# Rows of 19 small embedding tables by one-hot matmuls, with 13 gathers and four equal units, in a recommendation kernel on 8 cores

### Which function is being tuned?

```python
e = jnp.stack([tbl_0[ids[:, 0]], ..., tbl_31[ids[:, 31]]], axis=1)   # (b, 32, 16)
xk = x0 = e
for W in (W0, W1, W2):                                               # (32, hk-1, 64)
    xk = relu(einsum('bmd,bhd,mhk->bkd', x0, xk, W))
    outs.append(sum(xk, axis=2))
h = concatenate([concatenate(outs, axis=1), dense_ctx], axis=1)
h = maximum(h @ W_top1 + b_top1, 0.0)
h = maximum(h @ W_top2 + b_top2, 0.0)
y = h @ W_top3
```

### What was edited?

The fields are put in the order of their tables' sizes. The rows of the 19 smallest come from tables loaded whole, 8 or 10 rows to a partition: ScalarE squares the distance of each id to the middle of a partition's run, VectorE compares it, and TensorE multiplies the one-hot matrix by the table; VectorE then masks one row of the run and sums. The other 13 fields take one indirect DMA each for all 128 samples, straight from the ids. The samples are now four units of 512 columns, one transpose serves all, and GpSimd takes five tiles of each unit in layers 2 and 3. There are three accumulators, and `x_pool` is written first in most stages. Fourteen matmuls of zeros stand ahead of the one-hot ones.

```diff
-PARTS = ((0,), (1,), (2, 3))
+N = S * D
+H = N // 2
-RING = 10
+RING = 12
-KEPT = 3
+KEPT = 4
+WARM = 14
+ACCS = 3
...
+ROWS = 125
+RUNS = (8, 10)
+GROUPS = ((0, 0, 4), (0, 4, 4), (0, 8, 4), (0, 12, 1), (1, 0, 3), (1, 3, 3))
+IDS_PARTS = ((0, 8), (8, 5), (13, 6))
...
-    return () if layer == 1 or (layer, u) == (2, 0) else (4, 5, 6, 7)
+    return () if layer == 1 else (4, 5, 6, 7, 8)
...
+PIECES = [(1, 0, items(1, 0)), (2, 0, items(2, 0)), (1, 1, items(1, 1)), (3, 0, items(3, 0)), (2, 1, items(2, 1)),
+          (1, 2, items(1, 2)), (3, 1, items(3, 1)), (2, 2, items(2, 2)), (1, 3, items(1, 3)),
+          (3, 2, items(3, 2)[:CUT]), (2, 3, items(2, 3)), (3, 2, items(3, 2)[CUT:]), (3, 3, items(3, 3))]
...
         @block.sync
-            store(1)
...
+            sp.dma_start(ids_sb[:, :], ids).then_inc(ids_in, 16)
+            for i in range(len(IDS_PARTS)):
+                src = ids_t[part_of_ids(i)]
+                n = src.shape[0]
+                src = bass.AP(tensor=src.tensor, offset=src.offset, ap=[[0, ROWS], [1, n]])
+                sp.dma_start(ids_all[:, part_of_ids(i)], src).then_inc(ids_all_in[i], 16)
+                sp.dma_start(small_sb[:, part_of_tables(i)], small[:, part_of_tables(i)]).then_inc(small_tables_in[i], 16)
             sp.dma_start(pick_tile[:, :, :], p_tile).then_inc(picks_in, 16)
+            sp.dma_start(w_2[:, :, :], w2).then_inc(weights_in, 16)
+            sp.dma_start(w_3[:, :, :], w3).then_inc(weights_in, 16)
+            sp.wait_ge(turned, 1)
+            for u in range(1, V):
+                store(u)
...
         @block.gpsimd
-            pool.wait_ge(idx_ready, 1)
-            for v in range(V):
-                gather(v)
+            pool.wait_ge(ids_in, 16)
+            for m in range(FIRST_BIG, M):
+                nc.gpsimd.indirect_dma_start(
+                    rows[:, m * D:(m + 1) * D], None, tables[m - FIRST_BIG],
+                    bass.IndirectOffsetOnAxis(ap=ids_sb[:, m:m + 1], axis=0)).then_inc(gathered, 16)
...
         @block.vector
+            def find(i):
...
+                nc.vector.tensor_scalar(one_hot[:, part_of_ids(i)], distance[:, part_of_ids(i)], float(run * run) / 4, None,
+                                        ALU.is_lt).then_inc(one_hot_ready, 1)
+            def choose(g):
...
+                nc.vector.tensor_tensor(
+                    chosen[:, g % 2, 0:n].rearrange("p (f c d) -> p f c d", c=run, d=D),
+                    found[g][:, 0:n].rearrange("p (f c d) -> p f c d", c=run, d=D),
+                    mask[kind][:, at:at + count, :].rearrange("p f (c a) -> p f c a", a=1).to_broadcast([P, count, run, D]),
+                    ALU.mult).then_inc(chosen_ready, 1)
+                dve.wait_ge(chosen_ready, g + 1)
+                nc.vector.tensor_reduce(rows[:, m * D:(m + count) * D].rearrange("p (f d) -> p f d", d=D),
+                                        chosen[:, g % 2, 0:n].rearrange("p (f c d) -> p f d c", c=run, d=D),
+                                        axis=AX.X, op=ALU.add).then_inc(rows_ready, 1)
...
+            for g in range(len(GROUPS)):
+                choose(g)
+            dve.wait_ge(gathered, 16 * (M - FIRST_BIG))
+            dve.wait_ge(rows_ready, len(GROUPS))
+            nc.vector.transpose(xt[:, :].rearrange("p (d s) -> p d s", s=S),
+                                rows[:, :].rearrange("p (m d) -> p d m", d=D)).then_inc(turned, 1)
...
         @block.scalar
+            for i, (at, count) in enumerate(IDS_PARTS):
+                kind = at >= SMALL[0]
+                act.wait_ge(ids_all_in[i], 16)
+                nc.scalar.activation(distance[:, part_of_ids(i)], ids_all[:, part_of_ids(i)], ACT.Square,
+                                     bias=consts_sb[0:ROWS, kind:kind + 1]).then_inc(distance_ready, 1)
...
         @block.tensor
+            def look_up(g):
...
+                    last = nc.tensor.matmul(found[g][:, k * n:(k + 1) * n], one_hot[:, f * B:(f + 1) * B],
+                                            small_sb[:, start:start + n], start=True, stop=True)
...
+            pe.wait_ge(zeros_ready, 1)
+            for _ in range(WARM):
+                nc.tensor.matmul(acc[0][:, :], zeros[:, 0:P], zeros[:, :], start=True, stop=True)
+            for g in range(len(GROUPS)):
+                look_up(g)
...
```

More of the change, by code:

```diff
@@ L38, with field_of @@
 BASE_ROW = M - 1
-RING = 10
+RING = 12
 POOL_SLOTS = 3
-KEPT = 3
+KEPT = 4
+WARM = 14
+ACCS = 3
 H1, H2 = 512, 256
 H1T, H2T = H1 // P, H2 // P
-MAX_N = UNIT * max(len(parts) for parts in PARTS)
-def columns(u):
-    return UNIT * len(PARTS[u])
+SIZES = (1000, 1000, 1000, 1250, 12500, 125000, 125000, 1250, 1000, 1250, 1250, 125000, 1000, 1000, 12500, 125000,
+         12500, 125000, 125000, 12500, 1250, 1000, 125000, 1000, 1000, 12500, 1250, 1000, 12500, 1000, 1000, 1000)
+ORDER = tuple(f for size in (1000, 1250, 12500, 125000) for f in range(M) if SIZES[f] == size)
+ROWS = 125
+RUNS = (8, 10)
+SMALL = tuple(sum(n == ROWS * run for n in SIZES) for run in RUNS)
+FIRST_BIG = sum(SMALL)
+TABLE_AT = (0, SMALL[0] * RUNS[0] * D)
+TABLES = TABLE_AT[1] + SMALL[1] * RUNS[1] * D
+WHOLE = 1.5 * 2.0 ** 23
+GROUPS = ((0, 0, 4), (0, 4, 4), (0, 8, 4), (0, 12, 1), (1, 0, 3), (1, 3, 3))
+IDS_PARTS = ((0, 8), (8, 5), (13, 6))
+def field_of(kind, k):
+    return k if kind == 0 else SMALL[0] + k
 def pool_tiles(layer, u):
-    return () if layer == 1 or (layer, u) == (2, 0) else (4, 5, 6, 7)
+    return () if layer == 1 else (4, 5, 6, 7, 8)
 def steps_of(layer, u):
@@ L91 @@
 X_AT = {stage: i for i, stage in enumerate([o for o in STAGES if o[0] < 3])}
-ACC = {(1, 0): 0, (2, 0): 1, (1, 1): 0, (3, 0): 1, (2, 1): 0, (1, 2): 1, (2, 2): 1, (3, 1): 0, (3, 2): 1}
+BEGAN = list(dict.fromkeys(piece[:2] for piece in PIECES))
+ACC = {stage: n % ACCS for n, stage in enumerate(BEGAN)}
 def acc_before(stage):
-    began = list(dict.fromkeys(piece[:2] for piece in PIECES))
-    before = [o for o in began[:began.index(stage)] if ACC[o] == ACC[stage]]
-    return before[-1] if before else None
+    n = BEGAN.index(stage)
+    return BEGAN[n - ACCS] if n >= ACCS else None
 def places():
@@ L158, in build @@
     ACT = mybir.ActivationFunctionType
+    AX = mybir.AxisListType
     with ExitStack() as ctx:
@@ L168, in sem @@
             return ctx.enter_context(nc.semaphore(name))
[L170 to L178, removed]
@@ L179, in build @@
-        pick_tile = sb("pick_tile", [SPLIT * M, 1 + T, P], bf16)
[L180 to L189, removed]
@@ L190, in build @@
-        relu_out = sb("relu_out", [P, KEPT, MAX_N // 2])
+        scratch = {u: nc.dram_tensor(f"x0_scratch{u}", (COPIES * M, N), fp32, kind="Internal").ap() for u in range(1, V)}
+        ids_sb = sb("ids_sb", [P, M], i32)
+        consts_sb = sb("consts_sb", [P, 2 + RUNS[1]])
+        place = sb("place", [P, FIRST_BIG])
+        mask = [sb(f"mask{kind}", [P, SMALL[kind], RUNS[kind]]) for kind in range(2)]
+        xt = sb("xt", [P, N])
+        x0_rows = sb("x0_rows", [SPLIT * M, N])
+        first = {u: sb(f"first{u}", [P, N]) for u in range(1, V)}
@@ new lines, in build, with early @@
+        pick_tile = sb("pick_tile", [SPLIT * M, 1 + T, P], bf16)
+        spread = sb("spread", [P, 3, T * N])
+        def early(area, start, partitions, size):
+            assert start + size <= T * N
+            return spread[0:partitions, area, start:start + size]
+        ids_n = FIRST_BIG * B
+        ids_all = early(2, 0, ROWS, ids_n).bitcast(i32)
+        distance, one_hot = early(2, ids_n, ROWS, ids_n), early(2, 2 * ids_n, ROWS, ids_n)
+        small_sb = early(1, 0, ROWS, TABLES)
+        chosen = early(1, TABLES, P, 2 * N).rearrange("p (a n) -> p a n", n=N)
@@ new lines, in build @@
+        rows = early(1, TABLES + 2 * N, P, M * D)
+        prod = sb("prod", [P, RING * N])
+        prod_pool = sb("prod_pool", [P, POOL_SLOTS, N])
+        zeros = sb("zeros", [P, N], bf16)
+        square = sb("square", [M, 2, N])
+        x_pool = {stage: sb(f"x{stage[0]}_pool{stage[1]}", [P, N]) for stage in STAGES if stage[0] < 3 and stage[1] < 2}
+        for stage in STAGES:
+            if stage[0] < 3 and stage[1] >= 2:
+                x_pool[stage] = x_pool[stage[0], stage[1] - 2]
+        relu_out = sb("relu_out", [P, KEPT, H])
@@ L196, in build @@
         w_3 = sb("w_3", [P, T, K])
+        w_top1 = sb("w_top1", [P, 3, H1])
+        w_dense = sb("w_dense", [D, H1])
+        dense = sb("dense", [D, B])
+        w_top2 = sb("w_top2", [P, H1T, H2])
         w_top3 = sb("w_top3", [P, H2T])
@@ L199, in build @@
         b_2 = sb("b_2", [P, H2T])
+        h_1 = sb("h_1", [P, H1T, B])
+        h_2 = sb("h_2", [P, H2T, B])
         y = sb("y", [1, B])
         def tiles(u, t, n):
[L205 to L240, removed]
+            return spread[:, u % 3, t * N:(t + n) * N].rearrange("p (t n) -> p t n", n=N)
@@ new lines, in build @@
+        acc = [ps(f"acc{i}", [P, N]) for i in range(ACCS)]
+        bank = [ps(f"bank{i}", [P, N])[:, :] for i in range(5)]
```

(159 more changed lines are left out.)

185 lines of the change are left out of this document (70 added, 115 removed).

### What does the profiler show before the change?

How to read it: one execution, slowest core, us unless ns; L and a number is a source line. 1 busy time by engine, 2 the same in 40 slices (tenths; PEclk the granted TensorE clock), 3 DMA queues, 4 the chain that set the end, 5 groups by cost and what they waited for, 6 DMA issues and landing times.

```text
span 142.0 us, 1382 instructions; the slowest of 8 cores (122.2 to 142.0 us)
## 1 busy us (share of the span) xinstructions
PE 94.7 (67%) x525; PEld 41.3 (29%) x525; DVE 77.8 (55%) x72; ACT 36.7 (26%) x73; POOL 72.2 (51%) x63
## 2 busy tenths in 40 slices
PE   0000159951199009969989099959999579999964
PEld 0000122200024005635645032523234323356262
DVE  0010416022590059499993599399996599980050
ACT  0300046100631150392103900770002930000032
POOL 0778887888878800058940300049993089700000
PEclk9999999999999955999999956999999978999999
DMA  4891000006799400103899999960000970000000
GB/s 98 182 234 7 5 7 5 6 6 59 120 318 401 148 0 5 53 3 69 277 257 301 388 429 427 434 291 5 0 0 0 199 182 0 0 5 0 0 0 0
DMA packets 7065, 17.46 MB, mean 123 GB/s; under 512 B 2321, under 2 KB 4770, under 8 KB 6034
## 3 DMA queue, kind: packets, MB, share of 16 engines
q1 hardware_dynamic: 4338, 15.78, 33.8%
q0 software_dynamic: 1024, 0.26, 3.8%
q10 hardware_dynamic: 1696, 1.32, 3.4%
HBM read 16.78 MB, written 0.59 MB: 122 GB/s over the span
## 4 chain that ended last, share of the span: by engine, by line
PE 38%; DVE 15%; DMA 14%; another core or an unknown queue 13%; ACT 9%; issue 9%; ACTq 1%; SPq 0%; DVEq 0%
PE acc L557 30%; DVE prod L396 11%; DMA spread<-x_scratch 8%; ACT pair L483 4%; DMA w_sq<-wsq 4%; ACT x_pool L483 3%; PE pair L593 2%; DVE spread L434 1%; DMA x_scratch<-xt 1%; PE pair L655 1%; PE pair L594 1%; PE pair L614 1%; ACT relu_out L499 1%; PE pair L648 1%
## 5 line engine op out<-in xcount | busy, mean ns | idle before, releaser
L557 PE MATMUL acc<-prod,w 128*64 128x256 f32 (+1 forms) x352 | 66.2, 516 | 22.8 <-DVE prod L396 17.7
L396 DVE TENSOR_TENSOR prod<-spread,pair 128x1024 f32<-128x1024 f32 (+2 forms) x45 | 66.5, 1525 | 26.0 <-remote 8.7
L358 POOL TENSOR_TENSOR prod_pool<-spread,x_pool 128x512 f32<-128x512 f32 (+1 forms) x20 | 33.7, 1711 | 39.6 <-ACT x_pool L483 36.7
L557 PEld LDWEIGHTS acc<-prod,w 128*64 128x64 f32 x352 | 26.5, 154 | 55.7 <-issue 29.5
L344 POOL DMA_INDIRECT rows<-table,idx x32 | 30.5, 952 | 11.2 <-issue 7.7
L483 ACT ACTIVATE pair<-acc 64x256 f32<-64x256 f32 (+1 forms) x16 | 7.4, 463 | 36.2 <-PE acc L557 27.8
L557 PE MATMUL acc<-prod_pool,w 128*64 128x256 f32 (+1 forms) x80 | 14.9, 464 | 0.0
L614 PE MATMUL pair<-split,pick_x 128*32 128x128 bf16 x12 | 0.6, 304 | 16.9 <-DVE split L428 16.9
L512 ACT ACTIVATE spread<-pair 128x512 f32<-128x512 f32 x13 | 7.7, 597 | 14.7 <-PE pair L600 8.4
L600 PE MATMUL pair<-x_rows,pick_tile 96*128 96x512 bf16 x16 | 8.4, 588 | 3.9 <-DVE spread L434 2.3
L410 DVE TENSOR_REDUCE z<-relu_out 128x32 f32<-128x256 f32 x12 | 6.6, 589 | 8.0 <-ACT relu_out L540 8.0
(11 more groups left out here) (31 smaller groups left out, 28.6 us busy)
## 6 DMA issues: line engine op xcount, KB each, us to landing
spread<-x_scratch SPq DMA_DIRECT2D x3, 2048.0 KB, 21.8
spread<-x_scratch SPq DMA_DIRECT2D x5, 1024.0 KB, 11.6
w<-w ACTq DMA_DIRECT2D x2, 512.0 KB
spread<-x_scratch SPq DMA_DIRECT2D x2, 512.0 KB
spread<-wt SPq DMA_DIRECT2D x2, 384.0 KB, 5.2
x_scratch<-xt SPq DMA_DIRECT2D x3, 192.0 KB, 2.1
rows<-table,idx POOLq DMA_INDIRECT x32
first<-x_scratch SPq DMA_DIRECT2D x1, 512.0 KB, 8.9
```

Source lines behind the costliest of these rows:

```text
L358: nc.gpsimd.tensor_tensor(prod_pool[:, k % POOL_SLOTS, 0:columns(u)], tiles(u, t, 1)[:, 0, :], x_pool[layer - 1, u][:, :], ALU.mult).then_ ...
L396: nc.vector.tensor_tensor(prod[:, at * UNIT:at * UNIT + count * n].rearrange("p (t n) -> p t n", n=n), tiles(u, t, count), other.rearrange ...
L557: last = nc.tensor.matmul(to[K * blk:K * blk + K, 0:n], w, moving[:, blk * n:(blk + 1) * n], start=start, stop=stop)
```

### How long did it take before?

| what | value |
|---|---|
| median of 3 runs | 142.68 us (141.89 to 143.48) |
| the profiled execution: time, span of its slowest core (core 1) | 143.77 us, 142.0 us |
| spans of cores 0 to 7 | 123.5, 142.0, 122.2, 141.2, 128.4, 129.3, 128.9, 127.2 us |
| TensorE matmul busy (core 1) | 94.7 us, 67% |
| VectorE busy (core 1) | 77.8 us, 55% |
| GpSimd busy (core 1) | 72.2 us, 51% |
| chain that ended last on core 1, by engine | PE 38%, DVE 15%, DMA 14%, another core or an unknown queue 13%, ACT 9%, issue 9% |
| moved by DMA in the first three slices of 3.55 us (core 1) | 98, 182, 234 GB/s |
| first product on VectorE in the chain of core 1 | at 20.81 us |

### Faster or slower?

The kernel now needs 3.8% less time.

The changed kernel takes 137.73 us (median of 4 runs, 136.6 to 138.9), the kernel before 142.41 us (141.89 to 143.48). The ratio is 0.962, with a 95% interval of 0.952 to 0.973: faster by 3.8%. The time lies above the forecast's upper bound of 133 us. The profiled execution of the changed kernel took 138.9 us, with a span of 137.1 us on core 3. It is the slowest of the four, but no half of the chip stands out in it (median spans of 134.6 and 133.8 us).

A forecast was written before the change was run, and what follows sets the result against it. The prediction took gathers to bound the rewritten half, then TensorE and VectorE about equally. First product at 28 us, plus 72 of VectorE, about 8 of hand-overs and 12 for tower and tail, gave 120 us (112 to 133).

The forecast's parts named there:

- the one-hot loads at "about 12 us at the 182 to 234 GB/s of the early slices": Before the first product, the one-hot path loads some 2.5 MB more, about 12 us at the early slices' rate.
- masks and sums: After the one-hot loads, mask and sum run six times at perhaps 1.3 us each, before a transpose and two subtractions.
- in place of 28: The first product was estimated at 28 us, where core 1 had it at 20.8 before.
- Thirteen gathers end at about 22 us: At the head, 13 gathers left: 3.35 + 13 x 1.25 + 2.3 gives about 22 us for all units.
- The kernel before is bound by its gathers: In the half rewritten, core 2's waits run through 32 gathers 1.25 us apart; the last lands at 50.4 us.
- gain over 25: With gathers done early, the first unit pays 7 us and the other units gain over 25.
- part of that may remain: Cores 1 and 3 were 19 us behind their neighbours for a cause the chain doesn't name; part may stay.
- 72 us of VectorE, 8 of hand-overs and 12 for the tail: After the first product: VectorE's tiles, sums and copies 72 us, hand-overs while unit 0 fills 8, tower and tail 12.
- the 67 forecast: TensorE's 148 tiles at 0.45 us each make 67 us.
- its way to a slower result: Loads collide with gathers, head 45 us, unit 0's hand-overs at half TensorE clock, unnamed waits stay: near 150 us; slower 0.08.

### Why the prediction missed

The forecast was 120 us (112 to 133), faster with a chance of 0.88; measured were 137.73 us, faster by 3.8%. The direction was right and the size was not. The direction was in part luck: only cores 1 and 3 became quicker, by losing waits that the sum did not count, and the other six became slower, from 122.2 to 129.3 us before to 131.0 to 135.8 us after.

**The main cause of the measured outcome.** The time of the kernel before was set by its cores 1 and 3, at 142 us, on whose chains 18.9 and 20.5 us of waits without a named releaser stood between 24 and 51 us, while the first unit's work ran beside the gathers on GpSimd. In the changed kernel the gathers are issued before the first product, and these waits are gone from every core. (They vary: in one run of 18 the kernel before took 134.98 us, with cores 1 and 3 less late.) Leaving 24 of the 32 gathers out of the kernel before, with six memsets between them, took the waits away and brought it from 142.15 to 129.23 us. The change did not keep those 13 us, because its own head is long: the first product comes at 42.2 us. On core 3, 10.8 us of that come from the ids and tables being loaded over 125 partitions, which use 5 of the 16 DMA engines (share 0.32, 124 GB/s). With the same loads over 128 partitions the share was 0.99, the first product came at 31.4 us, and the kernel took 127.43 us.

**The step that failed: the one-hot loads at "about 12 us at the 182 to 234 GB/s of the early slices".** This rate was read from transfers over 128 or 96 partitions and used for 2.5 MB over 125. On 5 of 16 engines the last ids landed at 27.7 us and the last table at 32.7 us on core 3. The look-up matmuls had no term in the sum; with the loads over 128 partitions they stood 3.0 us on the chain of core 3. With masks and sums 1.0 us longer in all than forecast (six turns took 8.8 us, from 29.5 to 38.3, against 7.8), the first product came at 42.2 us in place of 28. Those 14.2 us are most of the 18.9 between the forecast and the profiled execution's 138.9 us. With the loads over 128 partitions the first product came at 31.4 us and the time, 127.43 us, lay in the forecast's range.

**Thirteen gathers end at about 22 us: nearly right, and not what ends the head.** The last was issued at 18.2 us, beside the heavy loads; the masks and sums that stand before the transpose ended at 38.2 us.

**The kernel before is bound by its gathers, so that the later units "gain over 25": wrong on the quick cores.** The chain of core 2 ran through the gathers, but another path was just as long. With 24 gathers left out VectorE still came to the last transpose at 49.3 us in place of 50.5, and the spans of core 2 were 119.7 to 127.3 us over four runs, where the kernel before had 121.3 to 126.7. A chain names one path; it does not say how far behind the next one is. The forecast's own sum of 120 us left core 2, at 122.2 us, a gain of only 2 us.

**Of the 19 us by which cores 1 and 3 were behind, "part of that may remain": the unnamed waits went altogether.** They are what the change gains, as no other core became quicker. The forecast saw the 19 us and gave them no place in the sum.

**72 us of VectorE, 8 of hand-overs and 12 for the tail, 92 us from the first product to the end: nearly right.** It was 137.1 - 42.2 = 94.9 us on core 3 and 91.7 to 95.0 us over the eight cores, and 94.5 us on core 3 with the loads over 128 partitions. The products took 62.4 us on VectorE against 63 forecast, and 1277 ns a tile on GpSimd as before. TensorE was busy for 85.9 us with its tiles in place of the 67 forecast: the first unit's hand-overs ran in part at half its clock, which the forecast named only on its way to a slower result. Core 2, at 1.00 (2.4 GHz) from 45 us on, needed 91.7 us; core 3, at a mean of 0.63 up to 60 us, needed 94.9. The remaining 1.8 us of the miss are the profiled time above its span, 138.9 against 137.1, which the sum left out.

**What else the change does.** The one-hot path is worth 7.2 us against 32 gathers in the same four-unit structure, which took 144.97 us. The 14 matmuls of zeros at the start are worth nothing: without them the kernel took 137.83 us, against 137.73 with them.

What makes the waits on cores 1 and 3, and why only there, stays open. They went with 24 gathers and six memsets left out, and 32 gathers with neither memsets nor other engines' products beside them showed none; which of these the waits need was not tried apart.

### What carries over to other kernels?

Look at the partition count of every new load before you take a rate for it: in this kernel loads over 125 partitions ran at 124 GB/s on 5 of 16 DMA engines and loads over 128 at 259 GB/s, and three padded rows were worth 10.3 us. Where the spans of the cores differ, read the slowest core's chain for itself, and ask of each change which of its waits goes away and whether the quick cores pay for it. Before a chain's gain is put into a sum, see when its consumer would have come to that point anyway.

### What did the runs show of the hardware?

Cores 1 and 3 alone had waits whose releaser had long been done: ScalarE began the first unit's ReLU at 36.2 us on core 1, some 7 us after TensorE had ended the sum at 28.8 us; on core 2 it began at 27.8 us, just as TensorE ended there. GpSimd issued gathers 1.21 to 1.22 us apart on cores 1, 3, 5 and 7 and 1.25 us apart on cores 0, 2, 4 and 6; as cores 5 and 7 had no such waits, this pitch does not bring them by itself.

A transfer over 125 partitions also took longer to issue: SyncE needed 5.65 us for the third broadcast of ids on core 3, and 0.95 us over 128 partitions.

Fourteen matmuls of zeros at the start did not make the matmuls behind them quicker. On core 3 the granted clock with them was 1.00 from 5 to 10 us and 0.62 from 10 to 15 us, where TensorE was busy for 0.92 and 0.31 of 5 us; the first 16 look-ups then took 3.59 us, against 3.76 us without the zeros.

A granted clock of 1.00 in the profile has to be set beside the length of a matmul. Without the zeros cores 0 and 4 are given a mean of 1.000, but the trace holds no clock record for these two cores. On core 0 a single pick matmul of 512 columns took 0.61 to 0.63 us between 42 and 56 us, as on core 3 of the same run at 0.50 (1.2 GHz); on core 2 of the changed kernel, at 1.00 (2.4 GHz) from 49 to 52 us, it took 0.40 us.
